# Cross-attention and an RWKV block on eight cores: the first half's norm bias added on VectorE, its keys from one mixed tensor

**Trace summary.** How to read it: one execution, slowest core, us unless ns; L and a number is a source line. 1 busy time by engine, 2 the same in 40 slices (tenths; PEclk the granted TensorE clock), 3 DMA queues, 4 the chain that set the end, 5 groups by cost and what they waited for, 6 DMA issues and landing times. The chain is left out here.

```text
span 166.1 us, 2387 instructions; the slowest of 8 cores (159.6 to 166.1 us)
## 1 busy us (share of the span) xinstructions
PE 150.0 (90%) x896; PEld 103.8 (63%) x896; DVE 117.4 (71%) x148; ACT 70.1 (42%) x171; POOL 32.7 (20%) x38
## 2 busy tenths in 40 slices
PE   7299899999999999999999597995899949999993
PEld 5035694568956966799597355455877205656852
DVE  0004727709819999999999999999999971625703
ACT  3010840010148861727889535815973302613410
POOL 0000601120001000320086990032780000000000
PEclk9959999997899999999999996999999978999999
DMA  5999999991000000000353000000000000000101
GB/s 107 227 293 325 339 322 334 341 332 75 4 0 0 2 4 0 0 0 4 80 107 66 0 4 0 0 0 0 0 4 0 0 0 0 4 0 4 44 19 63
DMA packets 6027, 12.89 MB, mean 78 GB/s; under 512 B 928, under 2 KB 3872, under 8 KB 4992
## 3 DMA queue, kind: packets, MB, share of 16 engines
q1 hardware_dynamic: 6016, 12.74, 25.5%
HBM read 11.16 MB, written 0.52 MB: 70 GB/s over the span
## 5 line engine op out<-in xcount | busy, mean ns | idle before, releaser
L746 DVE TENSOR_TENSOR_SCAN states<-decay,states 128x1032 f32<-128x1032 f32 (+1 forms) x17 | 36.2, 2164 | 0.4 <-ACT decay L961 0.3
L733 DVE TENSOR_TENSOR states<-vrep,k_sb 128x1024 f32<-128x1024 f32 (+1 forms) x11 | 18.6, 1693 | 4.2 <-ACT vrep L969 4.2
L756 DVE TENSOR_TENSOR states<-states,r_sb 128x2048 f32<-128x2048 f32 (+1 forms) x9 | 18.3, 2042 | 0.0
L1180 POOL COPY states<-carry 128x8 f32<-128x8 f32 x8 | 12.2, 1529 | 13.8 <-PE bank L436 13.7
L436 PE MATMUL bank<-states,heads 128*32 128x512 f32 x64 | 10.4, 661 | 4.3 <-DVE states L756 4.3
L1169 POOL TENSOR_TENSOR ln_rstd<-ln_var,half_neg 128x1 f32<-128x1 f32 x4 | 4.3, 1070 | 47.8 <-DVE ln_var L786 36.2
L1185 POOL COPY carry<-states 128x8 f32<-128x8 f32 x8 | 9.6, 1198 | 18.9 <-DVE states L746 18.9
L388 PE MATMUL bank<-xm,Wv 128*128 128x128 f32 x64 | 9.3, 314 | 0.3 <-issue 0.3
L624 DVE TENSOR_SCALAR th_ffn<-bank,bqk 128x512 f32<-128x512 f32 x1 | 0.8, 750 | 12.4 <-PE bank L304 12.4
L388 PEld LDWEIGHTS bank<-xm,Wv 128*128 128x128 f32 x64 | 8.9, 227 | 0.6 <-issue 0.5
L961 ACT ACTIVATE decay<-inv_diag 128x512 f32<-128x512 f32 x16 | 9.1, 637 | 0.1
(11 more groups left out here) (151 smaller groups left out, 284.2 us busy)
## 6 DMA issues: line engine op xcount, KB each, us to landing
Wv<-in_Wv SPq DMA_DIRECT2D x1, 1024.0 KB, 9.8
Wk<-in_Wk SPq DMA_DIRECT2D x1, 1024.0 KB, 12.6
Wr<-in_Wr SPq DMA_DIRECT2D x1, 1024.0 KB, 14.9
Wg<-in_Wg SPq DMA_DIRECT2D x1, 1024.0 KB, 17.5
Wo<-in_Wo SPq DMA_DIRECT2D x1, 1024.0 KB, 19.8
Wfk<-in_Wfk SPq DMA_DIRECT2D x1, 1024.0 KB, 22.4
Wfr<-in_Wfr SPq DMA_DIRECT2D x1, 1024.0 KB, 25.2
Wfv<-in_Wfv SPq DMA_DIRECT2D x1, 1024.0 KB, 27.0
```

Of the source, the lines that this page charges most:

```text
L733: v.tensor_tensor(st, v_rows, k_row, ALU.mult).then_inc(kv_ready, n)
L746: v.tensor_tensor_scan(st[:, cols], w[:, cols], st[:, cols], 0.0, ALU.mult, ALU.add).then_inc(scanned, GP // pieces)
L756: v.tensor_tensor(st, st, r_row, ALU.mult).then_inc(prod_ready, n)
L1180: g_.tensor_copy(states[:, buf(h, c), :, 0], first).then_inc(row0_ready, 1)
```

**Starting point.**

- time, median of 3 runs: 167.54 us (167.44 to 168.21)
- the profiled execution: 168.21 us, span 166.1 us on core 0
- spans of cores 0 to 7: 166.1, 159.6, 161.0, 164.8, 163.8, 164.6, 159.7, 165.1 us
- mean granted TensorE clock: core 0 0.958, core 3 0.979, core 4 0.999
- busy on core 0: PE 150.0 us (90%), DVE 117.4 (71%), ACT 70.1 (42%), POOL 32.7 (20%)

**Computes.**

```python
og = ((out - m) / sqrt(va + 1e-05)) * gn_w + gn_b      # per head of 16 channels
x1 = x + og * g @ Wo.T
xc = _ln(x1, ln2_w, ln2_b)
sx2 = concatenate([state[:, 0:1] - xc[:, :1], xc[:, :-1] - xc[:, 1:]], axis=1)
xk2 = xc + sx2 * ffn_maa_k
xr2 = xc + sx2 * ffn_maa_r
rr = sigmoid(xr2 @ Wfr.T)
kk = square(relu(xk2 @ Wfk.T))
return x1 + rr * (kk @ Wfv.T)
```

**Change tried.** For the first half, VectorE adds `gate_b` to the scaled output behind one more semaphore, and TensorE no longer multiplies it by Wo. `wfk_x` is gone. ScalarE scales `sx2` by ffn_k into `xk2`, ahead of the receptance's scaling, and both now stand ahead of the second half's gate; VectorE adds `xc` after `wkv_prod(1, 2, 2)`. TensorE multiplies the keys from `xk2` in one pass, all four outputs behind `wkv_reduce(1, 1)`.

```diff
@@ -490,22 +489,17 @@
                 ps = slots(claim(0, "fk"))
-                pe.wait_ge(xc_ready, 1 + SL)
+                pe.wait_ge(xk2_ready, SL)
                 for o in outs:
-                    for w, x in ((w_proj["Wfk"], xc[:, :, 1:HROW]), (wfk_x, sx2[:, :, toks(0)])):
-                        if o == 0 and w is wfk_x:
-                            pe.wait_ge(sx2_ready, SL)
-                            pe.wait_ge(sx2_first_ready, 1)
-                            pe.wait_ge(wfk_x_ready, SL)
-                        for s in range(SL):
-                            last = mm(ps[:, o, :], w[:, s, o, :], x[:, s, :], start=(w is not wfk_x and s == 0), stop=(w is wfk_x and s == SL - 1))
+                    for s in range(SL):
+                        last = mm(ps[:, o, :], w_proj["Wfk"][:, s, o, :], xk2[:, s, toks(0)], start=(s == 0), stop=(s == SL - 1))
                 if outs[-1] == SL - 1:
...
                 for s in range(SL):
-                    pe.wait_ge(xk2_ready, s + 1)
+                    pe.wait_ge(xk2_ready, SL + s + 1)
                     for o in range(SL):
@@ -581,9 +575,7 @@
             mix(1, MIX_G)
-            back_bias(0, range(0, 1))
             head_means(0, sq, sq_ready, var_of, var_filled)
-            back_bias(0, range(1, SL))
             back_wo(0)
@@ -591,9 +583,8 @@
             wkv_bonus(1)
-            back_fk(range(0, 2))
             wkv_reduce(1, 1)
-            back_fk(range(2, SL))
+            back_fk(range(0, SL))
             wkv_bonus_out(1)
@@ -772,10 +763,15 @@
-                step = SL if h == 0 else 1
-                for s in range(0, SL, step):
-                    r_row = rstd[:, toks(h)].unsqueeze(1).to_broadcast([P, step, T])
-                    v.tensor_tensor(yw[:, s:s + step, toks(h)], yw[:, s:s + step, toks(h)], r_row, ALU.mult).then_inc(normed, step)
+                if h == 0:
+                    r_row = rstd[:, toks(h)].unsqueeze(1).to_broadcast([P, SL, T])
+                    v.tensor_tensor(yw[:, :, toks(h)], yw[:, :, toks(h)], r_row, ALU.mult).then_inc(scaled, 1)
+                    dve.wait_ge(scaled, 1)
+                    dve.wait_ge(gate_b_ready, SL)
+                    v.tensor_tensor(yw[:, :, toks(h)], yw[:, :, toks(h)], gate_b[:, :, toks(h)], ALU.add).then_inc(normed, SL)
+                    return
+                for s in range(SL):
+                    v.tensor_tensor(yw[:, s, toks(h)], yw[:, s, toks(h)], rstd[:, toks(h)], ALU.mult).then_inc(normed, 1)
@@ -798,6 +794,12 @@
                     v.scalar_tensor_tensor(xk2[:, s, toks(h)], sx2[:, s, toks(h)], vecs["ffn_k"][:, s:s + 1], now, ALU.mult, ALU.add).then_inc(xk2_ready, 1)
+
+            def back_first_keys():
+
+                dve.wait_ge(xc_ready, 1 + SL)
+                dve.wait_ge(xk2_scaled, SL)
+                v.tensor_tensor(xk2[:, :, toks(0)], xk2[:, :, toks(0)], xc[:, :, 1:HROW], ALU.add).then_inc(xk2_ready, SL)
@@ -881,6 +883,7 @@
             wkv_prod(1, 2, 2)
+            back_first_keys()
             wkv_scan(1, 4)
@@ -1024,13 +1027,6 @@
-            def ffn_weights():
-
-                act.wait_ge(w_landed["Wfk"], 16)
-                act.wait_ge(front_filled, filled(1, "v"))
-                for s in range(SL):
-                    a(wfk_x[:, s], w_proj["Wfk"][:, s], ACT.Copy, scale=vecs["ffn_k"][:, s:s + 1]).then_inc(wfk_x_ready, 1)
-
             def back_apply(h):
@@ -1051,6 +1047,8 @@
                 act.wait_ge(sx2_first_ready, 1)
+                for s in range(SL):
+                    a(xk2[:, s, toks(h)], sx2[:, s, toks(h)], ACT.Copy, scale=vecs["ffn_k"][:, s:s + 1]).then_inc(xk2_scaled, 1)
                 for s in range(SL):
@@ -1127,7 +1125,6 @@
             gate_affine(0)
-            ffn_weights()
             evacuate(1, "k", k_sb, k_ready)
@@ -1146,8 +1143,8 @@
             back_shift(0)
+            back_scale_shift(0)
             front_gate(1)
-            back_scale_shift(0)
             gate_affine(1)
```

More of the change, by code:

```diff
@@ L133, in xattn_rwkv_kernel @@
         maa_w1x = [th_flat[:, s * NMIX * DM:(s + 1) * NMIX * DM] for s in range(SL - 1)] + [ctx_in[:, 0, 0:NMIX * DM]]
-        wfk_x = w_proj["Wv"]
         ln2_stat, ln2_mv, ln2_var, ln2_rstd = sb("ln2_stat", P, NH, 6), sb("ln2_mv", P, NH, 2), sb("ln2_var", P, NH), sb("ln2_rstd", P, NH)
@@ L194, in xattn_rwkv_kernel @@
         weighted, normed, gated, wo_filled, x1_ready = (sem(n) for n in ["weighted", "normed", "gated", "wo_filled", "x1_ready"])
-        gate_b_ready, wfk_x_ready = sem("gate_b_ready"), sem("wfk_x_ready")
-        sx2_scaled = sem("sx2_scaled")
+        gate_b_ready = sem("gate_b_ready")
+        sx2_scaled, xk2_scaled, scaled = sem("sx2_scaled"), sem("xk2_scaled"), sem("scaled")
         shift_diff_ready, shift_filled, sx2_first_ready = sem("shift_diff_ready"), sem("shift_filled"), sem("sx2_first_ready")
```

**Effect.** The kernel now needs 3.5% more time.

The changed kernel takes 173.49 us (median of 12 runs) against 167.58 us, a ratio of 1.0353 (95% interval 1.0325 to 1.0381): 5.9 us slower, where 2.3 us were forecast. Single runs came out longer, up to 178.59 us before and 181.66 us after, where in the latter some cores were granted 0.815 of the clock; the ratio leaves such runs out.

What follows compares the result with a forecast made beforehand. VectorE was taken to bound the scan stage; 0.55 us for the bias, 1.35 of wait and 0.7 of addition for the keys make 2.6 us, less a little for the clock: 169.9 us, 168.7 to 171.0 in 8 of 10 cases.

Steps and rivals of the forecast that it cites:

- VectorE bounds the stage: Scan of the second half's tokens: VectorE is busy nine tenths or more of every slice from the 13th to the 32nd.
- The bias addition: First half's output, behind the scaling by the reciprocal deviation: 0.75 us more on VectorE, net +0.55 us.
- a gap of 0.22 us: VectorE's idle time before the first half's batch statistics, forecast to close as the output product's end stays.
- The keys: Second addition, behind VectorE's product on columns 2 and 3: about 1.35 us of wait and 0.7 us of addition.
- What counts there is what VectorE gains, not what TensorE sheds.: Scan stage: only VectorE's added work or waits move the time, not the some 7 us of products taken off TensorE.
- The tail: End of the kernel: begins when VectorE's last product is done, so it moves by the whole sum of 2.6 us.
- a little off for a clock that could be granted more often to a less loaded TensorE: TensorE's granted clock: a small gain, given no size of its own, taken off the 2.6 us.

**Why the time came out as it did, and where the prediction was wrong.**

The change made the kernel 5.9 us slower (173.49 against 167.58 us), and 2.3 us were forecast. It has two causes of nearly the same size. VectorE, which is full in this stage, got 3.0 us of additions and waiting; and TensorE, with less to do, fell to half its clock twice, which took another 2.8 us (1.4 us ahead of the first half's batch statistics and 1.4 us in the second half's tail). The second cause was missing from the prediction.

- VectorE bounds the stage, and what it gains in work moves the end. Right. With TensorE kept busy by matmuls of ones at three places, the changed kernel took 169.33 us against 166.87 us of the kernel before on the same chip. That is 2.5 us more, where the prediction charged VectorE alone with 2.6 us. That these two are so close is partly luck: VectorE gained 3.0 us, and the matmuls of ones also took away dips that the kernel before had in its own tail (5.50 against 5.85 us from the last product of states to the centring).
- The bias addition: net 0.55 us forecast, 0.75 us measured (10.08 against 9.33 us from the first half's centring to its statistics). The forecast closed a gap of 0.22 us that core 0 showed; the other seven cores had none.
- The keys: 1.35 us of wait and 0.7 us of addition forecast; 1.56 us of wait and 0.69 us of addition measured. The mechanism was right, a chain of GpSimd's difference and four ScalarE scalings that VectorE outruns. With the addition moved behind one more scan, the stretch from the first half's statistics to the last product of states lost 1.65 us.
- "What counts there is what VectorE gains, not what TensorE sheds." This is the step that failed. The forecast set the Wo product's length at its old 3.6 us and only asked when it starts. Without the bias products TensorE idled 2.18 us instead of 1.13 ahead of the head means of the squares on core 3, and the granted clock fell from 1.00 to 0.50 (2.4 to 1.2 GHz) at 100.5 us. It then idled another 3.03 us and began the product at 104.51 us, still at half clock. The product took 6.78 us, and VectorE waited 2.21 us. In the kernel before, the clock fell at this place on only two of eight cores, and the bias products took up the slow time: it was back before the product. On the mean of the cores this is 1.4 us of the 5.9. That it is the shed work and not VectorE's addition was shown by a kernel with the bias products left out and no addition: the product took 5.1 to 6.7 us, and the stretch from the centring to the statistics 10.82 us on the mean of the cores instead of 9.45, with less to compute. On the same chip the change of the keys alone, bias products in place, took 9.58 us there. With matmuls of ones in the products' place the Wo product took 3.70 us again (3.60 on one core), and VectorE's wait was gone.
- The tail was taken to begin when VectorE's last product is done, and to keep its length. It begins there, but got 1.4 us longer (7.25 against 5.85 us from that product to the centring). The keys' products were halved, so TensorE idled 4.47 us ahead of its last reductions (3.49 on one core) instead of 1.6 or 2.5, and the reductions, the residual (2.08 against 1.13 us) and the head means ran at the low clock. The change of the keys alone had this too (7.05 us); with matmuls of ones ahead of the second and the last reduction it was 5.49 or 5.50 us on all eight cores.
- The forecast took "a little off for a clock that could be granted more often to a less loaded TensorE". The sign was wrong. The core means of the granted clock were 0.958 to 0.999 before and 0.929 to 0.959 after.

The Trainium skill describes the effect at work, on the page "TensorE: Matmul & The Clock Gate", section "HAM oscillation — how this bites in real kernels": in its example a wait between stretches of matmuls, some 3 to 5 us for a DMA, makes the engine throttle back, and the next stretch starts cold. The trace agrees that a stretch behind idle time can come at half rate, with 6.78 us against 3.60 for the Wo product. It differs from the example in the waits: here they were for ScalarE and VectorE, and the clock was down after one of 2.18 us, before the one of 3.03 us began.

What stays open: a gap of 2.5 us ahead of the last reductions left the clock up on some cores and down on others, in the kernel before as well, and no run told what decides it. With the bias alone moved, the tail from the last product of states to the centring took 6.62 us on the mean, though its gap was no longer than in the kernel before; with the bias products left out and no addition it took 6.34 us. Both ran on one chip, and no trace shows the kernel before on it, so whether that is the chip or the missing products is open. The matmuls of ones were put in ahead of the variance's head means and behind them together, so which of the two held the clock is open as well.

**What to carry to other kernels.**

Matmuls off the critical path can still hold up the clock for those on it: before work is taken off TensorE, look at all the idle time this opens in the stretch ahead of the next product that another engine waits for, and price that product at half the clock as well. The gap next to the product need not be the one at which the clock falls. In a stage where another engine is full, moving work onto it costs its whole duration (0.75 us here for a 128x512 addition of 0.69), and moving its operands' preparation through two other engines costs a wait on top, which a later place in the list can remove. When the slowest core's time is noisy, cut the bound engine's line at a few of its instructions and compare the stages core by core: here the stretch from the first half's statistics to the last product of states agreed within 0.02 us from core to core, where totals of one kernel varied by 4.

**What the runs showed of the hardware.**

Fillings of an unused bank, among them 12 matmuls of ones in 2.75 us and 14 in 3.29 us, made a kernel faster: from the first half's centring to the second half's, the mean of the cores fell from 45.5 us (11.60 + 26.61 + 7.25) to 42.4 us (10.28 + 26.60 + 5.50), by 3.1 us.

In the changed kernel a gap of 3.03 us on core 3 and of 3.07 us on core 4 stood ahead of Wo products of 6.78 and 5.10 us. Both cores were at the low level when the product began, but the full clock came back 6.2 us into it on core 3 and 2.9 us into it on core 4. So the same work left out cost 0.53 to 2.21 us of waiting from core to core, and the slowest core of this execution had the long end.

Two of GpSimd's small operations lasted here as long as VectorE's operation beside them. The difference of 128x4 took 2.22 us and ended as VectorE's product of 2.28 us did. Two copies of 128x8 took 4.41 us in the kernel before, beside two scans of 4.50 us; in the changed kernel, with VectorE waiting, 0.32 us:

```profile
119.38 4.41 POOL L1180 COPY states<-carry 128x8 f32<-128x8 f32 x2
```

```profile
121.34 0.32 POOL L1177 COPY states<-carry 128x8 f32<-128x8 f32 x2
```

The Trainium skill's page "Trainium Architecture — The Big Picture", section "What this means for kernel authors", says that the two engines share a port pair and that it is "an exclusive lock (not a bandwidth split)". The trace agrees, with 4.41 against 0.32 us. On one core of the kernel with matmuls of ones in the bias products' place, the difference began later beside the product, took 1.76 us and again ended with it. Read this way, the difference could not end before VectorE's own product beside it, and so the wait for the keys could not be shorter than ScalarE's scalings behind it; no run here moved the difference away from that product.
